# Two-layer graph attention and a graph convolution: another load order of the weights, attention vectors of the second layer by TensorE, and a new order of stages

### What is the reference?

```python
# x (64,128,256) f32, adj (64,128,128) int32
h = relu(layernorm(x))
mask = (adj > 0) | eye(128)
def gat(h, W, a_src, a_dst, b):           # H heads of F
    xl = (h @ W).reshape(B, N, H, F)
    e = leaky_relu((xl*a_src).sum(-1)[:, :, None] + (xl*a_dst).sum(-1)[:, None], 0.2)
    attn = softmax(where(mask[..., None], e, -1e9), axis=1)
    return einsum("bsdh,bshf->bdhf", attn, xl) + b
h = elu(gat(h, W1, att_src1, att_dst1, b1))      # W1 256x512, H=4
x = x + gat(h, W2, att_src2, att_dst2, b2)       # W2 512x256, H=1
h = relu(layernorm(x))
x = x + h + einsum("bni,doi->bno", h, W3) + take(label_bias, adj).sum(2)
```

### Which lines change?

W1 is the only transfer on ScalarE's queue ahead of its stages. The rows of the first layer's attention vectors go to SyncE's queue behind the first pair of graphs, and the second pair waits until W1 has landed. W2, W3 and the label rows are issued from stages in slots -4 and -2. The two attention vectors of W2 now come as four rows of 128, are transposed by TensorE, and multiplied with W2 transposed by TensorE (eight transposes, copied out by ScalarE in turn_w2, and eight matmuls with two columns) in place of two products and two reductions on VectorE. The constants that VectorE writes at the start are in three parts: those needed first, layer1_consts, and layer2_consts. The lists of stages of all four compute engines have a new order; the placeholder stages count1, count2 and release2 are gone, with waits of the same kind inside low_rows1, low_scores2 and stats2. Preparing W3 is moved from slot 0 to slots 2 to 4, and taking the excess off b2 from slot 1 to slot 2.

```diff
...
                     sp.wait_ge(s_bn1, g - 2)
+                elif g:
+                    sp.wait_ge(s_w1dma, 16)
                 sp.dma_start(of_graph(x_all, g, D, 2).rearrange("n (g c) -> n g c", g=2),
...
                              adj_v[:, bass.ds(g, 2), :]).then_inc(s_adj[p // 2], 16)
+                if first(g):
+                    for j, a in enumerate((att_src1, att_dst1)):
+                        sp.dma_start(rows_in[:, j, :], a.rearrange("h f -> (h f)").unsqueeze(0)).then_inc(s_rowsdma, 16)
+                    sp.dma_start(rows_in[:, 2, :], b1.unsqueeze(0)).then_inc(s_b1dma, 16)
 
...
 
-            pipeline(pool, [(inverse_std1, -3), (low_w1, -2), (mask_off_diagonal, -2), (add_bias2, 1), (low_w2, -1), (inverse_std2, 4), (normalise1, 0), (normalise2, 3), (split_h1, 1)])
+            pipeline(pool, [(inverse_std2, 3), (mask_off_diagonal, -3), (inverse_std1, -4), (low_w2, 0), (normalise2, 2), (normalise1, -1), (split_h1, 0), (low_w1, -3), (add_bias2, 1)])
 
...
         def _(act):
-            for j, a in enumerate((att_src1, att_dst1)):
-                act.dma_start(rows_in[:, j, :], a.rearrange("h f -> (h f)").unsqueeze(0)).then_inc(s_rowsdma, 16)
             act.dma_start(w1_f[:, :, :], W1.rearrange("(k p) n -> p k n", p=128)).then_inc(s_w1dma, 16)
-            act.dma_start(rows_in[:, 2, :], b1.unsqueeze(0)).then_inc(s_b1dma, 16)
-            act.dma_start(w2_f[:, :, :], W2.rearrange("(k p) n -> p k n", p=128)).then_inc(s_w2dma, 16)
-            for j, a in enumerate((att_src2, att_dst2)):
-                act.dma_start(att2_bc[:, j, :], a.broadcast_to([128, D])).then_inc(s_w2dma, 16)
-            act.dma_start(b2_bc[:, :], b2.unsqueeze(0).broadcast_to([128, D])).then_inc(s_w2dma, 16)
-            for j in range(2):
-                act.dma_start(w3_f[:, j, :, :], W3[j].rearrange("(k o) i -> o k i", o=128)).then_inc(s_w3dma, 16)
-            act.dma_start(lab[:, :, :], label_bias[0:2, :].unsqueeze(0)).then_inc(s_labdma, 16)
+
+            def load_w2(g, p):
+                if not first(g):
+                    return
+                for j, a in enumerate((att_src2, att_dst2)):
+                    act.dma_start(att2_rows[j * KD:(j + 1) * KD, :], a.rearrange("o (k c) -> (o k) c", k=KD)).then_inc(s_att2dma, 16)
+                act.dma_start(w2_f[:, :, :], W2.rearrange("(k p) n -> p k n", p=128)).then_inc(s_w2dma, 16)
+                act.dma_start(b2_bc[:, :], b2.unsqueeze(0).broadcast_to([128, D])).then_inc(s_b2dma, 16)
+
+            def load_w3(g, p):
+                if not first(g):
+                    return
+                for j in range(2):
+                    act.dma_start(w3_f[:, j, :, :], W3[j].rearrange("(k o) i -> o k i", o=128)).then_inc(s_w3dma, 16)
+                act.dma_start(lab[:, :, :], label_bias[0:2, :].unsqueeze(0)).then_inc(s_labdma, 16)
+
+            def turn_w2(g, p):
+                if not first(g):
+                    return
+                for j in range(KD):
+                    act.wait_ge(s_w2T, j + 1)
+                    act.activation(w2_turned[:, j, :], pC[j][:, :], ACT.Copy).then_inc(s_w2turned, 1)
 
...
                     return
-                act.wait_ge(s_consts, 1)
+                act.wait_ge(s_lay2, 1)
                 act.wait_ge(s_labparts, 1)
...
                     return
-                act.wait_ge(s_w2dma, 64)
+                act.wait_ge(s_w2dma, 16)
                 act.activation(w2_hi[:, :, 0:D], w2_f[:, :, :], ACT.Copy).then_inc(s_w2hi, 1)
 
-            pipeline(act, [(high_w1, -4), (copy_b1, -4), (exp1, 1), (relu_h, -1), (elu_exp, 2), (score_rows2, 3), (exp2, 4), (no_edges, -4), (score_rows1, -1), (high_w2, -2), (high_h1, 2), (extra1, 0), (copy_PT2, 4), (features2, 3), (copy_PT1, 1), (place_label_rows, 4), (relu_h2, 5), (extra2, 3)])
+            pipeline(act, [(load_w3, -2), (extra2, 4), (exp1, 1), (relu_h, -1), (exp2, 4), (elu_exp, 2), (features2, 3), (score_rows2, 3), (no_edges, -4), (turn_w2, 0), (high_w2, -1), (copy_PT2, 4), (high_h1, 2), (score_rows1, -1), (load_w2, -4), (extra1, 0), (place_label_rows, 5), (relu_h2, 5), (copy_PT1, 1), (high_w1, -3), (copy_b1, -3)])
 
...
 
-            for p in range(2):
-                dve.memset(ab2[p][:, :].bitcast(F32), 0.0)
-            dve.memset(w1_att_cols[:, :, :, :].bitcast(F32), 0.0)
             dve.memset(one_row[:, :], 1.0).then_inc(s_one, 1)
             dve.memset(minus_ones[:, :], -1.0)
-            dve.memset(label_rows[:, :].bitcast(F32), 0.0).then_inc(s_consts, 1)
+            dve.memset(w1_att_cols[:, :, :, :].bitcast(F32), 0.0).then_inc(s_consts, 1)
 
             dve.wait_ge(s_ident, 6)
-            dve.tensor_copy(ident_r[:, :], ident[:, :])
-            dve.tensor_copy(ident_bf[:, :], ident[:, :])
-
             dve.tensor_tensor(row_marks[:, 0:H], ident[:, H:2 * H], ident[:, 2 * H:3 * H], ALU.add)
...
             for p in range(2):
-                dve.tensor_copy(rhs1[p][:, :, :], row_marks[:, 0:H].unsqueeze(2).broadcast_to([128, H, 128]))
-                dve.tensor_copy(rhs2[p][:, :], row_marks[:, H:H + 1].broadcast_to([128, 128]))
-                dve.tensor_copy(lhs1[p][:, :], row_marks[:, H + 2:H + 3].broadcast_to([128, 128]))
-            for p in range(TURN):
-                dve.tensor_copy(lhs2[p][:, :], row_marks[:, H + 1:H + 2].broadcast_to([128, 128]))
-            for p in range(2):
-                link(dve.memset(ab2[p][:, 0:LO + 1:LO].bitcast(F32), 1.0))
-            dve.tensor_copy(ident_bf[:, 0:1], ident[:, 0:1]).then_inc(s_consts, 1)
+                dve.tensor_copy(lhs1[p][:, :], row_marks[:, H + 2:H + 3].broadcast_to([128, 128])).then_inc(s_consts, 1)
+
+            def layer1_consts(g, p):
+                if not first(g):
+                    return
+                for p in range(2):
+                    dve.tensor_copy(rhs1[p][:, :, :], row_marks[:, 0:H].unsqueeze(2).broadcast_to([128, H, 128]))
+                dve.tensor_copy(ident_bf[:, :], ident[:, :]).then_inc(s_consts, 1)
+
+            def layer2_consts(g, p):
+                if not first(g):
+                    return
+                for p in range(2):
+                    link(dve.memset(ab2[p][:, :].bitcast(F32), 0.0))
+                    dve.memset(ab2[p][:, 0:LO + 1:LO].bitcast(F32), 1.0)
+                    dve.tensor_copy(rhs2[p][:, :], row_marks[:, H:H + 1].broadcast_to([128, 128]))
+                for p in range(TURN):
+                    dve.tensor_copy(lhs2[p][:, :], row_marks[:, H + 1:H + 2].broadcast_to([128, 128]))
+                dve.memset(label_rows[:, :].bitcast(F32), 0.0)
+                dve.tensor_copy(ident_r[:, :], ident[:, :]).then_inc(s_lay2, 1)
+
+            def turn_att2(g, p):
+                if not first(g):
+                    return
+                dve.wait_ge(s_att2T, 1)
+                dve.tensor_copy(att2_cols[:, :, :].rearrange("p j k -> p (j k)"), pA[:, 0:2 * KD]).then_inc(s_att2cols, 1)
 
...
                     return
+                dve.wait_ge(s_w1dma, 16)
                 dve.wait_ge(s_spread, 2)
...
 
-            def weigh_w2_src(g, p):
-                if not first(g):
-                    return
-                dve.wait_ge(s_w2dma, 64)
-                link(dve.tensor_tensor(w2_att[:, 0, :].rearrange("p (k n) -> p k n", k=KH), w2_f[:, :, :],
-                                       att2_bc[:, 0, :].unsqueeze(1).broadcast_to([128, KH, D]), ALU.mult))
-                dve.tensor_reduce(w2_scores[:, 0, :], w2_att[:, 0, :].rearrange("p (k n) -> p k n", k=KH), AX.X, ALU.add)
-
-            def weigh_w2_dst(g, p):
-                if not first(g):
-                    return
-                link(dve.tensor_tensor(w2_att[:, 1, :].rearrange("p (k n) -> p k n", k=KH), w2_f[:, :, :],
-                                       att2_bc[:, 1, :].unsqueeze(1).broadcast_to([128, KH, D]), ALU.mult))
-                link(dve.tensor_reduce(w2_scores[:, 1, :], w2_att[:, 1, :].rearrange("p (k n) -> p k n", k=KH), AX.X, ALU.add))
-                scores = w2_scores[:, :, :].rearrange("p j k -> p k j")
+            def split_w2_scores(g, p):
+                if not first(g):
+                    return
+                dve.wait_ge(s_w2sc, 1)
+                scores = pF[:, 0:2 * KH].rearrange("p (k j) -> p k j", j=2)
+                dve.tensor_reduce(w2_total[:, :], pF[:, 0:2 * KH], AX.X, ALU.add)
                 link(dve.tensor_copy(w2_hi[:, :, D:C2], scores))
...
                 dve.wait_ge(s_w2sum, 1)
+                dve.wait_ge(s_b2dma, 16)
                 dve.tensor_copy(excess_high[:, :], pY[:, D:D + 1])
...
 
```

(66 more changed lines are left out.)

### Where does the old version spend its time?

One profiled execution on the slowest core, in us unless ns is written; L12 is line 12 of the kernel. 1 busy time (PEld: TensorE's weight loads), 2 busy tenths in 40 slices (PEclk: granted clock), 3 DMA queues, 4 the chain that ended last, 5 costly groups with the idle time before them and its releaser, 6 DMA issues.

```text
span 498.2 us, 14971 instructions
## 1 busy us (share of the span) xinstructions
PE 471.5 (95%) x3428; PEld 423.6 (85%) x3428; DVE 433.4 (87%) x1885; ACT 399.8 (80%) x1476; POOL 324.8 (65%) x492
## 2 busy tenths in 40 slices
PE   4588999999999999999999999999999999999875
PEld 1366899999999999999999999999999999999853
DVE  6987898889989998999989998999989999898654
ACT  3258888888888888888888888888888888888831
POOL 3435776676766776677767766777666766776631
PEclk9999999999999999999999999999999999999996
DMA  7111111111011111111111111110111111000001
GB/s 210 45 33 34 36 56 33 56 55 57 23 54 54 54 40 46 54 54 42 34 53 54 54 33 53 54 54 30 46 54 54 54 33 53 22 24 25 21 23 42
DMA packets 29146, 23.70 MB, mean 48 GB/s; under 512 B 1976, under 2 KB 28860, under 8 KB 29120
## 3 DMA queue, kind: packets, MB, share of 16 engines
q1 hardware_dynamic: 27328, 21.44, 14.0%
q10 hardware_dynamic: 1792, 1.98, 1.5%
HBM read 14.56 MB, written 8.39 MB: 46 GB/s over the span
## 4 chain that ended last, share of the span: by engine, by line
PE 84%; issue 3%; DVE 1%; POOL 1%; ACT 1%; ACTq 0%; POOLq 0%; DVEq 0%
PE pA L913 11%; PE pY L925 6%; PE pX L886 6%; PE pY L926 6%; PE pY L927 6%; PE pX L887 6%; PE pX L888 6%; PE pC L950 5%; PE pA L906 5%; PE pF L969 3%; PE pF L970 3%; PE pF L971 3%; PE pH L958 3%; PE pZ L898 3%; PE pZ L895 3%
## 5 line engine op out<-in xcount | busy, mean ns | idle before, releaser
L437 ACT ACTIVATE L<-L,nmax 128x128 f32<-128x128 f32 x256 | 99.1, 391 | 5.0 <-DVE nmax L739 3.6
L331 POOL TENSOR_TENSOR h_lo<-h,h_hi 128x512 fp32r<-128x512 f32 x64 | 82.2, 1284 | 20.8 <-ACT h_hi L488 20.5
L347 POOL TENSOR_TENSOR P<-L,rsum 128x512 f32<-128x512 f32 x64 | 66.6, 1041 | 38.8 <-DVE rsum L745 38.7
L925 PE MATMUL pY<-w_hi,h_hi 128*128 128x258 f32 x256 | 76.2, 297 | 1.4 <-POOL h_lo L331 1.4
L926 PE MATMUL pY<-w_lo,h_hi 128*128 128x258 f32 x256 | 72.6, 284 | 0.0
L927 PE MATMUL pY<-w_hi,h_lo 128*128 128x258 f32 x256 | 72.2, 282 | 0.0
L453 ACT ACTIVATE elu_e<-pA,minus_ones 128x512 f32<-128x512 f32 x64 | 44.0, 688 | 32.0 <-PE pA L913 32.0
L913 PE MATMUL pA<-PT,xl 128*128 128x128 f32 x512 | 67.7, 275 | 0.0
L751 DVE SCALAR_TENSOR_TENSOR h<-elu_e,pA 128x512 f32<-128x512 f32 x64 | 44.0, 688 | 22.7 <-ACT elu_e L453 20.0
L913 PEld LDWEIGHTS pA<-PT,xl 128*128 128x128 f32 x512 | 62.2, 192 | 0.1
L739 DVE CUSTOM_DVE_ANT_0 L<-pZ,L 128x128 f32<-128x128 f32 x256 | 58.8, 286 | 3.1 <-ACT L L432 3.0
(11 more groups left out here) (154 smaller groups left out, 1601.4 us busy)
## 6 DMA issues: line engine op xcount, KB each, us to landing
x_all<-in_x SPq DMA_DIRECT2D x32, 256.0 KB, 2.8
out<-x_all SPq DMA_DIRECT2D x32, 256.0 KB, 2.2
adj_all<-in_adj SPq DMA_DIRECT2D x32, 128.0 KB, 2.5
x_all<-in_L_gnn_W ACTq DMA_DIRECT2D x2, 512.0 KB, 6.8
rhs<-lhs SPq DMA_DIRECT2D x64, 6.0 KB
rhs<-lhs SPq DMA_DIRECT2D x64, 1.0 KB
x_all<-in_L_gnn_weights ACTq DMA_DIRECT2D x2, 256.0 KB, 7.9
x_all<-in_L_gnn_att_src ACTq DMA_DIRECT2D x1, 128.0 KB, 7.0
```

What stands on the lines that cost most here:

```text
L331: pool.tensor_tensor(h1_lo[p][:, :, :].rearrange("p a b -> p (a b)"), h1[p][:, :], h1_hi[p][:, :, :].rearrange("p a b -> p (a b)").bitcast ...
L347: pool.tensor_tensor(P1[p][:, :, :], L1[p][:, :, :], rsum1[p][:, :].unsqueeze(2).broadcast_to([128, H, 128]), ALU.mult).then_inc(s_P1, 1)
L437: last = act.activation(L1[p][:, h, :], L1[p][:, h, :], ACT.Exp, bias=nmax1[p][:, h:h + 1], scale=-1.0, accum_out=sum1[p][:, h:h + 1])
L925: pe.matmul(pY[:, 0:C2], h1_hi[p][:, k, :], w2_hi[:, k, :], start=(k == 0), stop=False)
```

### How long did it take before?

| | |
|---|---|
| median of 3 runs | 499.34 us (498.61 to 500.34) |
| span of the profiled execution | 498.2 us |
| busy TensorE matmul / weight load | 471.5 us (95%) / 423.6 us (85%) |
| busy VectorE / ScalarE / GpSimd | 433.4 us (87%) / 399.8 us (80%) / 324.8 us (65%) |
| granted TensorE clock | full to the last few microseconds |

### Faster or slower?

Slower: a run takes 1.5% more time than it did.

The changed kernel takes 507.20 us (median of 4 runs, 505.67 to 509.26), the kernel before 499.68 us beside it: a ratio of 1.0151, 95% interval 1.0123 to 1.018. It is slower by 1.5%, where 493.8 us, 1.1% faster, was forecast. The profiled execution, of 505.67 us and the fastest of the four, has a span of 503.9 us; that of before has 498.2 us.

The account below looks back on a forecast made before the run. It took TensorE, never out of matmuls from 60 to 470 us, to bound the steady stretch and VectorE the start. Terms of 3 + 3.5 - 1 = 5.5 us off the start, none in the tail, gave 493.8 us (489.5 to 499.0).

Parts of the forecast that it names:

- the steady stretch keeps its pace: From 60 to 470 us: TensorE, busy 100 of 100 us with unchanged matmuls per graph, neither gains nor loses time.
- The rival named: Steady stretch: P2 wanted one projection earlier, VectorE reordered; 0.1 us in 64 slots, 6.4 us, about 501 us; slower: 0.09.
- W1 some 3 us sooner, and with it the first scores: Start: W1 alone beside the first pair lands some 3 us sooner, the 6 us chain stays, first scores 3 us sooner.
- 3 to 4 us from the W2 products: Start: VectorE no longer makes two W2 products and two reductions between low_rows1 and the first maxima; 3 to 4 us gained.
- less 1 us for TensorE: Start: TensorE's added transposes, small matmuls and weight loads mostly fall into idle time; perhaps 1 us shows as loss.
- 5.5 us: Start: the sum of the terms, 3 + 3.5 - 1, taken off the start.
- The tail: Last graphs: the P2 transpose moves ahead of project1, nothing covers the wait there; no gain or loss counted.
- TensorE's wait of 4.1 us for P2: Tail: TensorE waits 4.1 us for P2 of the last graphs, with nothing to cover that wait in the new order.

Follow-up runs that it names:

- the kernel with TensorE's old order: The changed kernel with the order of before for the recurring stages on TensorE alone, the other engines keeping the new one; 626.04 us, ratio 1.2544.
- low_h2 and inverse_std1 first: The changed kernel with low_h2 ahead of residual1 on VectorE and inverse_std1 first in GpSimd's list, ahead of inverse_std2; 504.25 us, ratio 1.0078.

### Why was the prediction wrong?

**Outcome.** It said 493.8 us (489.5 to 499.0); measured were 507.20 us beside 499.68 us. The main cause: in the new order VectorE runs low_h2 (the low part of h2, which frees the PSUM bank pH) behind residual1, stats2 and aggregate2, so it holds up TensorE's transpose_h, which writes that bank, by about 0.17 us in nearly every slot (a slot is the time from one graph's first projection to the next one's). The slot went from 7.03 to 7.20 us, which is 9.97 us from graph 6 to graph 63. With low_h2 alone moved to between residual1 and stats2, everything else of the change kept, the kernel took 496.26 us and the slot 7.00 us. With low_h2 one place further ahead, before residual1, that wait went too, but the kernel took 506.33 us: nine slots of 7.88 us came in its place, in which VectorE's layer_norm1, late by then, took 1.29 us beside a GpSimd instruction. With low_h2 alone moved behind stats2, leaky2 and aggregate2 in the kernel before, that kernel took 525.49 us.

**The step that failed: the steady stretch keeps its pace.** The prediction took "TensorE is busy 100 of 100 us and its matmuls per graph stay the same" for a guarantee. It isn't one: all engines work through fixed lists and hand each other the same few PSUM banks, so a slot lasts as long as its longest closed chain. In the changed kernel that chain can be read off the timeline:

```profile
217.68 0.23 PE L989 MATMUL pC<-ident_r,ab 128*72 128x128 f32 x1
218.02 0.27 ACT L485 ACTIVATE lhs<-pC 40x128 fp32r<-40x128 f32 x1 [0.27 <-PE pC L989]
219.39 0.57 ACT L456 ACTIVATE L<-pZ 128x512 f32<-128x512 f32 x1
220.10 0.29 DVE L761 CUSTOM_DVE_ANT_0 L<-pZ,L 128x128 f32<-128x128 f32 x1 [0.30 <-ACT L L456]
...
222.67 0.41 PE L917 MATMUL pH<-ident,hn 128*128 128x128 f32 x2
...
224.89 0.23 PE L989 MATMUL pC<-ident_r,ab 128*72 128x128 f32 x1
```

From start to start it goes: transpose_h at 222.67 us to the matmul of transpose_scores2 at 224.89 us, 2.22 us; from that matmul a slot earlier (217.68 us) to ScalarE's copy at 218.02 us, 0.34 us; ScalarE in its order to extra1 at 219.39 us, 1.37 us; to VectorE's leaky1 at 220.10 us, 0.71 us; leaky1, residual1, stats2 and aggregate2 to low_h2 at 222.09 us, 1.99 us; to the next transpose_h, 0.58 us. The sum is 7.21 us, the slot. Starts around any such loop add up to the slot; what marks this one is that each stage of it begins as soon as the one before it in the loop lets it. Where the loop goes from one engine to the next, 0.11 to 0.16 us lie between the end there and the start here, and from 60 to 470 us ScalarE waited for transpose_scores2 56 times, VectorE for extra1 52 times and transpose_h's weight load 56 times, in some 57 slots. None of these engines is full (VectorE 90%, ScalarE 87% busy). With low_h2 behind residual1 the part from leaky1 to low_h2 is 1.18 us (210.47 to 211.65 us), low_h2 ends 0.79 us before transpose_h begins, so the chain has slack there; TensorE's waits from 60 to 470 us come to 5.2 us, all ahead of transpose_h2, and it is busy 100 of 100 us (100 to 200 us).

**The rival named was nearly the loss.** The prediction named a wait of 0.1 us a slot from the new order, with 501 us (its own terms, 493.8 + 6.4, give 500.2) and a chance of 0.09 of slower. A wait in each slot did come, of 0.17 us, but at another place: the prediction looked for it at P2 (the attention weights of layer 2, whose transpose moved ahead of project1), and P2 held nobody up in the steady stretch. The chance was far too low for a change that rewrites four lists.

**W1 some 3 us sooner, and with it the first scores: W1 right, the scores wrong.** The second load of x waits for W1 and was issued at 5.41 us, so W1 had landed by then, about 3 us sooner than before (8.3 us). But the first product needs W1 and the attention vectors spread by TensorE. Their transfers now stand behind the first x and adj on SyncE's queue; the spread began at 6.15 us (3.87 us before), and the product at 8.30 us in place of 9.04 us. With the spread sooner little more would come of it: the new order puts layer_norm1 ahead of the product, and it waited 1.24 us for rstd, until 7.93 us; in the kernel with TensorE's old order, where the spread began at 5.90 us, the product followed layer_norm1 by 0.33 us, at 8.19 us. The 3 us of the sum were 0.7 us at the product and 0.95 us at the first score_terms1.

**3 to 4 us from the W2 products, less 1 us for TensorE: too much.** Of the two products and two reductions only the second pair stood between low_rows1 (18.22 us) and the first maxima (25.89 us), not all four as the prediction has it: the product from 20.61 us and its reduction, to 24.70 us. The first project1 started 3.24 us sooner, which is 2.3 us beyond the 0.95 us of score_terms1. In total the start was ahead by 4.1 us at graph 6 in the profiled execution; in three other kernels with the same start and the same TensorE order (low_h2 ahead of residual1, low_h2 behind residual1, low_h2 and inverse_std1 first) it was ahead by 1.7 to 2.2 us, and there project1 came 1.6 to 1.7 us sooner beyond what score_terms1 gained. On TensorE the eight transposes of W2 (from 15.19 us, where it had sat idle before) took 1.93 us and the eight small matmuls (from 20.65 us) 1.84 us; what of it showed was not measured apart.

The profile of the changed kernel has a good start: its other three runs took 507.1 to 509.26 us. So 5.5 us was too much by 1.4 us at the least, by over 3 us in the others. A part of the difference is the rate of TensorE in the first projection. It begins so in the kernel before:

```profile
22.49 0.73 PE L886 MATMUL pX<-w_hi,hT_hi 128*128 128x512 f32 x1
23.02 0.63 PE L887 MATMUL pX<-w_lo,hT_hi 128*128 128x512 f32 x1
```

And so in the changed kernel:

```profile
19.25 0.40 PE L936 MATMUL pX<-w_hi,hT_hi 128*128 128x512 f32 x1
19.49 0.40 PE L937 MATMUL pX<-w_lo,hT_hi 128*128 128x512 f32 x1
```

The six matmuls of this projection took 2.68 us before (22.49 to 25.17 us), 1.40 us in the changed kernel (19.25 to 20.65 us), and 2.25 us in the one of 496.26 us (20.03 to 22.28 us), so up to 1.3 of the 4.1 us come from here. The granted clock of the profile does not tell these apart: it is 1.00 in all three at that time. It does fall a little later in some: from 25 to 28 us the changed kernel has 0.50 (1.2 GHz; TensorE had been busy all the time from 19 to 22 us, and two thirds of it from 22 to 25 us), the one of 496.26 us has 0.55 there, the kernel before has 1.00 throughout its first 37 us, and the kernel before with low_h2 late has 0.53 from 31 to 34 us. So the first tens of microseconds differ from execution to execution, and what share of the start the clock takes was not measured.

**The tail: right in its number, not in its reason.** No gain or loss was counted, and graph 63 to the end took 34.01 us against 34.15 us. But the prediction expected TensorE's wait of 4.1 us for P2 to stay, and it fell to 0.3 us; other waits of the tail, 1.5 us for ScalarE's copy of P2's transpose among them, stand in its place.

### What carries over to other kernels?

When a change touches the order of stages, don't reason from the busy share of the bounding engine: follow each bank or buffer that two stages share once around all engines, and look for a loop in which every stage begins as soon as the one before it ends. The starts around any loop add up to the slot, so the sum proves nothing; the gaps, and a run with one stage moved, do. Count matmuls in 100 us rather than busy time, and lay one slot beside the same slot of before; a wait of 0.17 us is nothing in one slot and 2% in all. Where the start and the steady order are changed together, time them apart, since here one stage at the wrong place turned a gain of 0.8% (496.26 us) into a loss of 1.5% (507.20 us).

### What did the runs show that was not expected?

- A wait that recurs in each slot was listed as "PEld ... <- issue: 12.0, 56", not under the stage that caused it; only 3 of the waits (1.1 us) carried the name of low_h2.
- Two VectorE instructions of 0.41 us of which the second waits for the first start 0.51 us apart (residual1 at 220.95, stats2 at 221.46 us); with another between them each starts 0.34 and 0.33 us behind the last. Filling such a pause is worth 0.18 us of VectorE a slot (0.51 - 0.33). The Trainium skill, "VectorE: DVE Perf Modes", section "The DRAIN you can't avoid", says of eight copies that a semaphore after each cost nothing extra, and that a next instruction which is not held starts earlier. The 0.34 us from start to start agree with the second; the first does not carry over to this pair, where the wait costs 0.18 us.
- layer_norm1 took 0.41 us or 1.29 us for the same work, and 0.1 us in its start decided: 1.28 or 1.29 us in the nine slots in which it began 0.09 to 0.10 us ahead of a GpSimd instruction of 1.04 us, 0.41 us in the two in which it began 0.11 and 0.15 us ahead (all with low_h2 ahead of residual1).
- Three places of low_h2 in VectorE's list, one to three steps apart, gave 506.33 us (ahead of residual1), 496.26 us (between residual1 and stats2) and 507.20 us (behind aggregate2).
